# Transposing expert 0's rows chunk by chunk, with filler products on TensorE at three changes of stage

### What does this kernel compute?

```python
def reference(x, ctx, mask, W, b, Wg, W1, W2, W3, W_out, w_gate, w_up, w_down):   # x: (4, 1024, 256)
    x = x + _L0_xattn_ref(_layernorm(x), ctx, W, b)
    x = x + _L0_ffn_ref(_layernorm(x), Wg, W1, W2, W3)          # mixture of 8 experts
    x = x + _L1_xattn_ref(_layernorm(x), ctx, ctx, mask, W_out) # 16 heads, 154 keys
    x = x + _L1_ffn_ref(_layernorm(x), w_gate, w_up, w_down)    # quantized, 768 wide
    return x

def _L0_ffn_ref(x, Wg, W1, W2, W3):
    ...
    top_vals, token_idx = jax.lax.top_k(scores, capacity)   # 8 experts, 512 of 4096 rows each
    token_w = jax.nn.softmax(top_vals, axis=-1)
    xg = x_flat[token_idx]
    h = silu(einsum('eic,ehc->eih', xg, W1)) * einsum('eic,ehc->eih', xg, W3)
    y = einsum('eih,ech->eic', h, W2) * token_w[..., None]
    ...                                                     # scatter-add into the rows

def _L1_ffn_ref(x, w_gate, w_up, w_down):   # act_qdq: scale by the largest |value| of the whole tensor
    x = act_qdq(x)
    up = act_qdq(x @ lpbq_dequant(w_up).T)
    gate = act_qdq(x @ lpbq_dequant(w_gate).T)
    gate = act_qdq(gate * fixed_qdq_u16(sigmoid(gate)))
    o = act_qdq(gate * up)
    return o @ lpbq_dequant(w_down).T
```

### What does the change do?

Expert 0's first three gathered chunks signal semaphores of their own, and their transposes stand earlier in TensorE's program, between the last steps of the search; only the fourth chunk's two transposes are left behind the last landing. Since `e_got[0]` is no longer raised by the first three chunks, the thresholds of later waits on it change. Around these transposes there are 2, 4 and 5 more fillers. In the feed-forward part 7 fillers stand behind the first up tile's products, ahead of the spread of the gate maxima; one wait with 28 fillers ahead of the last spread becomes four waits, each with its own fillers (12, 8, 5 and 8), and 5 fillers behind it become 7.

```diff
+        e_first = [sem(f"e_first{k}") for k in range(CT - 1)]
...
         def gather(pool, e, dst):
             for k in range(CT):
+                got = e_first[k] if e == 0 and k < CT - 1 else e_got[e % 2]
                 pool.indirect_dma_start(dst[:, k, :], None, row_dram,
-                                        bass.IndirectOffsetOnAxis(ap=idx[:, e, k:k + 1], axis=0)).then_inc(e_got[e % 2], 16)
+                                        bass.IndirectOffsetOnAxis(ap=idx[:, e, k:k + 1], axis=0)).then_inc(got, 16)
...
                 listed(0)
                 listed(1).then_inc(d_sum, 1)
+                def first_rows(k):
+                    pe.wait_ge(e_first[k], 16)
+                    for c in range(DC):
+                        pe.transpose(bank[0][:, c * CAP + k * P:c * CAP + (k + 1) * P], xg0[:, k, c * P:(c + 1) * P], ident)
+
                 spread(0)
                 pe.wait_ge(d_mid, 8)
                 pe.matmul(bank[1][:, 512:512 + E], ones, picked_sums[:], start=True, stop=True).then_inc(d_sum, 1)
+                kept_warm(2)
                 listed(2)
                 kept_warm(4)
                 listed(3).then_inc(d_sum, 1)
+                first_rows(0)
                 spread(1)
+                kept_warm(4)
+                first_rows(1)
+                kept_warm(5)
+                first_rows(2)
                 kept_warm(5)
...
                     product(ux[1 - q % 2], j, UPPER + LOWER).then_inc(u_mm, 1)
                     if r == 0:
+                        for _ in range(7):
+                            pe.matmul(bank[3][:, 0:TB], uwh[:, 0:P], ux[1][:, 0, 0:TB], start=True, stop=True)
                         spread(1, 2)
                 for _ in range(16):
                     pe.matmul(bank[3][:, 0:P], ident, ident, start=True, stop=True)
                 spread(2, 2)
                 pe.wait_ge(m_w, 1 + PAIRS)
-                pe.wait_ge(k_om, FT - 6)
-                kept_warm(28, 3)
+                for left, n in ((6, 12), (3, 8), (2, 5), (1, 8)):
+                    pe.wait_ge(k_om, FT - left)
+                    kept_warm(n, 3)
                 spread(3, 1)
-                kept_warm(5)
+                kept_warm(7)
...
-                        pe.wait_ge(e_got[i], e * (8 * CT) + (16 * CT - 8 * CT * i))
+                        pe.wait_ge(e_got[i], e * (8 * CT) + (16 + 16 * i))
...
-                    pe.wait_ge(e_got[0], 16 * CT)
+                    pe.wait_ge(e_got[0], 16)
+                    k = CT - 1
                     for c in range(DC):
-                        for k in range(CT):
-                            mm = pe.transpose(bank[0][:, c * CAP + k * P:c * CAP + (k + 1) * P], xg[0][:, k, c * P:(c + 1) * P], ident)
-                        mm.then_inc(e_half, 1)
+                        pe.transpose(bank[0][:, c * CAP + k * P:c * CAP + (k + 1) * P], xg[0][:, k, c * P:(c + 1) * P], ident).then_inc(e_half, 1)
```

### What does the profiler show before the change?

The page is one execution under the profiler, slowest core; times in us unless marked ns, Lnnn a source line. Parts: engine busy times, 40 slices in busy tenths (PEclk is TensorE's granted clock), DMA queues, the critical chain, the costliest instruction groups (busy, mean ns, idle before and its releaser), DMA issues.

```text
span 758.5 us, 12133 instructions
## 1 busy us (share of the span) xinstructions
PE 643.2 (85%) x4243; PEld 387.1 (51%) x4243; DVE 622.7 (82%) x1304; ACT 530.0 (70%) x713; POOL 305.4 (40%) x249
## 2 busy tenths in 40 slices
PE   6883049999999789999999999989999995028998
PEld 5761024666666544466455645644444443016887
DVE  5998896998999699886887877989997998995433
ACT  2134663777675648898998986666657996996873
POOL 5345615478674527361343110015413444891000
PEclk9997557999999999999999999999999998558999
DMA  9946665466753480000041001021103412101443
GB/s 307 334 131 215 204 165 162 110 149 161 193 140 38 83 287 1 1 22 2 1 147 36 1 29 45 13 83 56 56 0 123 156 60 107 56 0 56 147 133 111
DMA packets 59542, 78.17 MB, mean 103 GB/s; under 512 B 7904, under 2 KB 48224, under 8 KB 59488
## 3 DMA queue, kind: packets, MB, share of 16 engines
q1 hardware_dynamic: 49936, 60.58, 24.0%
q0 software_dynamic: 7872, 14.82, 9.0%
q10 hardware_dynamic: 1680, 2.08, 0.8%
HBM read 50.07 MB, written 27.39 MB: 102 GB/s over the span
## 4 chain that ended last, share of the span: by engine, by line
PE 59%; DVE 16%; ACT 9%; POOL 4%; issue 2%; DMA 1%; POOLq 0%; DVEq 0%
PE bank L2570 11%; PE bank L2303 9%; PE bank L2247 8%; PE bank L2602 5%; PE bank L1584 4%; PE bank L1641 4%; PE bank L1626 3%; PE bank L1694 3%; DVE above L850 2%; PE bank L1656 2%; DVE qx L1307 2%; PE bank L1599 2%; PE bank L1665 2%; PE bank L1621 2%; ACT wgateT L2196 1%
## 5 line engine op out<-in xcount | busy, mean ns | idle before, releaser
L1307 DVE TENSOR_REDUCE qx<-bank 128x4 f16<-128x616 f32 x128 | 98.1, 801 | 21.8 <-PE bank L1584 20.2
L1440 ACT ACTIVATE x<-bank,bic 128x512 f32<-128x512 f32 x160 | 104.7, 691 | 15.9 <-PE bank L1626 12.1
L2247 PE MATMUL bank<-ux,uwh 128*128 128x512 f16 x384 | 92.1, 382 | 0.4 <-ACT ux L2141 0.3
L2247 PEld LDWEIGHTS bank<-ux,uwh 128*128 128x128 f16 x384 | 37.6, 98 | 46.6 <-issue 1.9
L1584 PE MATMUL bank<-Kb,qTb 128*128 128x308 bf16 x256 | 52.6, 297 | 2.0 <-DVE qx L1307 1.1
L2247 PE MATMUL bank<-ux,uwl 128*128 128x512 f16 x192 | 50.2, 385 | 0.0
L1232 POOL CAST qx<-q 128x1024 f16<-128x1024 f32 x8 | 8.5, 1066 | 98.1 <-PE bank L1599 87.3
L2523 ACT ACTIVATE wgateT<-bank,qs 128x512 f32<-128x512 f32 x32 | 22.0, 686 | 33.1 <-PE bank L2570 33.0
L2303 PE MATMUL bank<-uwh,oh 128*128 128x256 f16 x192 | 45.0, 279 | 0.0
L2303 PE MATMUL bank<-uwl,oh 128*128 128x256 f16 x192 | 44.9, 279 | 0.0
L1626 PE MATMUL bank<-qT,K 128*128 128x512 f16 x128 | 44.4, 380 | 0.3
(11 more groups left out here) (460 smaller groups left out, 1886.2 us busy)
## 6 DMA issues: line engine op xcount, KB each, us to landing
x_dram<-x SPq DMA_DIRECT2D x4, 1024.0 KB, 5.3
xr<-in_w1T SPq DMA_DIRECT2D x8, 512.0 KB, 4.0
xr<-in_w3T SPq DMA_DIRECT2D x8, 512.0 KB, 4.8
xr<-in_w2T SPq DMA_DIRECT2D x8, 512.0 KB, 6.6
row_dram<-xn SPq DMA_DIRECT2D x8, 512.0 KB, 3.2
x_dram<-xr SPq DMA_DIRECT2D x8, 512.0 KB, 3.1
x<-x_dram SPq DMA_DIRECT2D x8, 512.0 KB, 4.8
xT<-in_xT SPq DMA_DIRECT2D x7, 512.0 KB, 7.6
```

Of the source, the lines that this page charges most:

```text
L1307: dve.tensor_reduce(qx[:, k, g * GH:(g + 1) * GH, MROW].rearrange("p (u h) -> p u h", u=2), pair[i][:].rearrange("p (u x) -> p u x", u=2)[ ...
L1440: act.activation(dst, S_[u % 2], ACT.Exp, bias=bic[:, s // 2, int(tail):int(tail) + 1], scale=1.0 / 16).then_inc(p_done, 1)
L2247: mm = pe.matmul(bank[j][:, m * TB:(m + 1) * TB], w[:, c * HI + cols:c * HI + cols + P], x[:, part, c * TB:(c + 1) * TB], start=(w is uwh ...
```

### How fast was the old version?

| | |
|---|---|
| device time, median of 3 runs | 756.82 us (756.14 to 758.7) |
| the profiled execution: own time, span | 760.35 us, 758.5 us |
| PE busy, share of the span | 643.2 us, 85% |
| DVE busy | 622.7 us, 82% |
| ACT busy | 530.0 us, 70% |
| POOL busy | 305.4 us, 40% |
| mean granted TensorE clock | 0.928 |
| expert products begin | about 123 us |
| up tiles begin | about 568 us |
| down tiles begin | about 690 us |

### What was predicted before the run?

TensorE was taken to bound the experts' stage and last product stage, with VectorE's and ScalarE's short chains ending the waits between; 0.8 + 0.3 + 1.7 = 2.8 us, 756.8 to 754.0 us, range 752.0 to 756.6.

### Did it help?

Change in run time: -0.46%.

| | before | after |
|---|---|---|
| device time, median (8 runs each) | 758.96 us | 755.59 us |
| lowest to highest | 756.14 to 759.41 us | 754.42 to 755.91 us |
| ratio | | 0.9954, 95% interval 0.9939 to 0.9968 |
| profiled execution: own time | 760.35 us | 754.42 us |
| its span | 758.5 us | 752.6 us |

The change makes the kernel faster by 0.46% (0.32 to 0.61%), 3.4 us between the medians. The two profiled executions lie 5.9 us apart, more than the medians: the one of before is slower than its median and the one of after is the fastest of its eight. So the two traces say where time can be saved, and not yet how much on the median.

What follows compares the result with a forecast made beforehand.

Steps and rivals of the forecast that it cites:

- the first place: Expert 0's transposes and fillers after the last gathered chunk lands: earlier transposes and an earlier clock rise, net gain 0.8 us.
- a queue in front of the last chunk: Fourteen fillers and two transposed chunks ahead of expert 0's last chunk; at the low clock they end near 123 us, past the landing.
- the 4 us that were feared: At expert 0, if the clock stays low through the new fillers, the last transposes start 4 us late.
- The second place: Seven fillers fill a 1.66 us wait ahead of the gate maxima's spread and keep the clock: gain 0.3 us.
- the last place: Fillers behind each last maximum hold the clock; 3.6 us of half-speed products become 1.8 us, gain 1.7 us.
- The feared slower end: Clock low through expert 0's new fillers, experts 1.4 us late, clock falling around the last spread: 757.9 us; slower 0.07.

### Why the prediction's total held while two of its terms missed

The prediction said 756.8 to 754.0 us, 2.8 us or 0.37% less, in a range of 752.0 to 756.6 us. Measured: 755.59 us, 3.4 us or 0.46% less (interval 0.32 to 0.61%). Direction, range and total held. The starting value was low: it was the median of three runs, and over eight the kernel before takes 758.96 us.

**The main cause of the measured gain is the first place,** expert 0's transposes and the fillers around them. With the earlier transposes and the fillers around them alone, the kernel took 756.82 us against 759.09, 0.26% less (0.15 to 0.38%), over half of the whole 0.46%. The stretch from the second listing products (TensorE's last steps of the search) to expert 0's unbroken run of products shortened from 16.4 to 16.9 us to 13.9 to 14.2 us. It has two halves, each shown by itself. The transposes behind the last landing fall from eight to two; with this order alone the stretch took 15.3 us. And the clock stands at 1.00 when the last chunk lands, so that six fillers take 1.3 us of the chain instead of 2.4 to 2.6 us and no product of expert 0 runs at half speed; with the fillers alone it took 15.2 us. On the median the two halves gave 0.08% (from -0.04 to 0.19%) and 0.14% (0.02 to 0.26%), so which is the larger is not settled, while together they are clear.

Few of the eleven new fillers bring the rise of the clock forward. Counted from the start of the second listing products it rose after 15.2 to 16.2 us in the three traces with the old code there, and after 6.2 to 7.7 us in the four with the new fillers: before the nine of them behind the last listing products had begun, and behind only the first two, which fill a pause of 0.9 us that the kernel before has. With the eight transposes left behind the last landing it rose early too, after 6.2 us, so there the two fillers were the only change ahead of it. With the earlier transposes and no new filler it rose after 7.2 us, but fell again at 118.6 us, ahead of the last two transposes at 119.41 us, while with all eleven it stayed at 1.00. So the other nine may be what keeps the clock up; no run has the first two alone.

**The failed step: the net gain of the first place was put at 0.8 us, and it measured 2.0 us (0.26% of 759.09 us; the medians lie 2.3 us apart) and 2.6 us in the mean of the traces.** The prediction priced the fourteen fillers behind the last listing products, nine of them new, as a queue in front of the last chunk, with the clock rising only somewhere on the way. In the trace after, the clock rose at 113.6 us, before the first of them was issued at 114.87 us; groups of five took 1.24 us instead of 2.32, and the last two transposes began at 118.34 us with no wait for the landing. That chunk's transfer was issued at 115.21 us and landed 2.9 us later, at about 118.1 us, so the queue stood past the landing by 0.2 us, and by 0.3 us in the trace of the first place alone, not by the 4 us that were feared. The prediction also left out that a clock which has already risen shortens the six fillers between the transposes and expert 0, by 1.3 us; it counted only 0.4 us of half-speed products.

**The second place, the seven fillers ahead of the spread of the gate maxima, was sized right as far as the traces show.** The prediction gave 0.3 us, as ScalarE had waited only 0.29 us for the up tile. The stretch fell from 5.73 to 5.33 us: the twelve products of that up tile, 4.4 us on the chain before, took 2.6 us at the clock of 1.00, but then ScalarE's own work sets when it copies them, and 0.4 us is what came through, 0.3 us against the mean of the seven traces with the old code. In the one of those seven in which the clock held without these fillers the stretch took 5.34 us, the same as with them, so it is the clock that pays. No run has these fillers alone; the whole change against the one without these fillers is 0.46% against 0.35%, which the intervals don't separate.

**The mechanism at the last place, the fillers ahead of the last spread, was right and its term was too large.** The prediction took the 3.6 us of half-speed down tiles as a fixed cost of the kernel before and gave 1.7 us. Where the clock fell, 68.3 to 69.3 us passed from VectorE's first integers (the start of the down tiles) to the end, and 67.8 us with the new waits. The 0.3 us of the spread itself were seen in one execution of five. But in two of five executions with the old code the clock did not fall, once behind 2.18 us of idle time, longer than the 2.08 us behind which it fell, and in one execution it fell although the idle time was only 0.68 us. The last place alone measured 758.62 us against 759.09, 0.07% (from -0.06 to 0.20%), about 0.5 us and not apart from nothing on the median; in the mean of the traces it is 0.7 us. The prediction read one execution as the rule. In three of three executions with the new code the clock held.

The two misses, 1.2 us or more too little and about 1 us too much, cancelled: the total was near by luck as much as by its reasons. The feared slower end, a clock low through the new fillers so that the experts start 1.4 us late (by its own figures, 4 us less the 1.5 us saved in transposes, it would be 2.5 us), was seen in none of the four traces that have the fillers.

The Trainium skill, in "TensorE: Matmul & The Clock Gate", section "Part 1: The HAM clock gate (the 'warmup' mystery)", says that the default is the throttled state and that "activity releases the throttle"; the rise to 1.00 at 113.6 us, behind work of TensorE without a listed pause since 108.44 us, agrees. But in the kernel before TensorE worked from 111.08 to 117.9 us with no pause above 0.32 us, and the clock stayed at 0.50 until 123.8 us. The same section says that the monitor runs freely of the kernel's start, so that the transition varies by 500 ns to either side from run to run. By that rule it should move here too, and it does, by a little more: with the same code at the first place it came 6.5 us behind the second listing products in one execution and 7.7 us in another, 1.2 us apart.

### What carries over to other kernels?

A stage that begins with a transfer in pieces can take each piece as it lands, and the fillers belong ahead of the last landing, not only behind it: those behind it are themselves on the path, and here they cost 2.4 to 2.6 us at the low clock and 1.3 us at the high one. Those ahead of it cost only what they run past the landing, 0.2 to 0.3 us here. Before a fall of the clock is priced from one trace, see whether it is there in a second one; the same stretch of the same kernel took 69.3 us in one execution and 67.8 us in another. Fillers that are hung on several waits of the other engine end close to the real work whether the clock is high or low, while one block of 28 ended 0.57 us ahead of it in one execution and 2.08 us in another; where the clock rose late they ran past it by 0.2 us.

### What did the runs show of the hardware that was not expected?

- The clock did not follow the idle time alone. Behind 2.18 us of idle time and the small products of the last spread it stayed at 1.00, and behind 2.08 us and the same products it fell to 0.50. Behind only 0.68 us there, and 0.37 and 0.50 us at the next two waits, it fell too, at 688.6 us. At the spread of the gate maxima, with 1.66 us and then 0.54 us of idle time in seven executions, it fell in six and held in one (5.34 us for the stretch instead of 5.52 to 5.73).
- The rise moves as well. At the old 28 fillers it came about 2.8 us behind the first filler in one execution and 5.9 us in another.
- Without any new filler ahead of it, with only a chunk's transposes moved, the clock rose at 115.1 us and fell again at 118.6 us, so the earlier transposes acted on the clock too; whether they did so by their work or by the moment was not tried.
